# Feed-forward stage: experts before the shared layers, split expert input, 128-slot ranges, GpSimd splits the weights

## The chip, the cores and the metric

The kernel is written for one core of a Trainium2 chip. Times are device microseconds of that core; lower is better. Before the change three runs gave 1747.57, 1749.16 and 1749.61 us, median 1749.16 us. The rows below come from one further execution, recorded by the hardware profiler, which took 1754.52 us and has a span of 1752.9 us.

## The reference, cut to what matters

A graph network layer, a mixture of 16 experts, a graph attention layer and a second feed-forward run one after the other on 1250 rows of 512 values. Only the last is touched:

```python
flat = _layernorm(x)                       # applied to the residual stream x
mu, var = ...                              # a second norm on top, with ln_scale and ln_bias
flat = (flat - mu) * rsqrt(var + LN_EPS) * ln_scale + ln_bias
h_shared = _swiglu(flat @ shared_in_w.T)   # 512 -> 2 x 1024, silu(a) * b
out_shared = h_shared @ shared_out_w.T + shared_out_b
# router: the better of 2 groups, then 2 of its 4 experts, softmax weights
h_expert = _swiglu(flat @ expert_in_w.T)   # one input layer for all experts
for e in range(8):
    routed = routed + comb[:, e:e + 1] * (h_expert @ expert_out_weight[e].T)   # 1024 -> 512
x = x + out_shared + routed
```

Each row goes to two experts, 2500 row-expert pairs in all. On the inputs that the reference draws, the eight experts get 351, 358, 386, 601, 253, 199, 202 and 150 pairs.

## The kernel before, in words

The stage is `feedforward_stage` (from L1560). The rows lie in ten tiles of 125. Each engine has one instruction list, written out by hand; the order of the code is the order on the engine, and counting semaphores tie the lists together. Nothing is scheduled by a program.

1. Two norms per tile on VectorE (L1757 to L1784), with two square roots on ScalarE (L1904, L1907); GpSimd adds the shared bias to X (L1705). TensorE turns each tile (L1986) and multiplies by the gate weights (L2006).
2. Expert input layer, `expert_rows(m)` for m = 0 to 19, two for each tile: 8 products of type f32, 125x512 (L1998). ScalarE takes silu, VectorE multiplies (L1747). GpSimd scatters each finished tile to `f_rows_in` in HBM by indirect DMA, sorted by expert (L1716). VectorE works out the places in `Dispatch.vector` after m = 2 (its matmuls stand ahead of m = 5).
3. Shared input layer: 8 chunks j of the hidden width, three column spans of 500, 500 and 250 (L2039). Each factor is held as two fp32r parts, high and low, and each product is three matmuls: high by high, high by low, low by high.
4. Shared output layer: for each tile 8 products of type f32 (L2054), one for the biases (L2056), VectorE adds to X (L1875).
5. Expert output layer, a loop over experts and within it over groups of 256 sorted rows ("slots"), two halves of 128 each: SyncE loads a half (L1681), TensorE turns it (L2067, 8 turns), ScalarE and VectorE split it into high and low (L1956, L1867), TensorE makes 24 fp32r products of 128x512 (L2086). The weights of the next expert are loaded raw by a GpSimd DMA (L1723), and split by ScalarE (L1950) and VectorE (L1861). VectorE copies the result (L1888), ScalarE's queue stores it (L1976). Groups of an expert are rounded up to 256 rows.
6. When all is stored, GpSimd gathers the results of each tile by 20 indirect DMAs (L1735), VectorE adds them with their weights (L1896), and SyncE writes the output (L1691).

Early in the kernel, in `graph_stage`, SyncE clears a scratch area in HBM (L431).

## Time and profile before

| | |
|---|---|
| median of three runs | 1749.16 us (1747.57 to 1749.61) |
| profiled execution: time, span | 1754.52 us, 1752.9 us |
| busy: PE / DVE / ACT / POOL | 86% / 47% / 37% / 18% of the span |
| feed-forward stage | 1150.6 to 1752.9 us |

PE is TensorE, DVE VectorE, ACT ScalarE, POOL GpSimd, SP SyncE. An entry such as "L2086 PE MATMUL fbank<-WHIGH,SHIGH x208" is line, engine, operation, what is written from what, and how many. An f32 product is two MATMUL records, an fp32r product one. "PEld" is the load of the stationary operand, which runs beside the matmuls. A row's last bracket is how long the engine sat idle ahead of it and what ended the wait.

### The profile page before, as it was taken

To read this page: it belongs to the slowest core of one execution; us is meant where nothing else is said; L and a number is where in the kernel's file an instruction comes from. 1 tells how busy PE (TensorE), PEld (TensorE's weight loads), DVE (VectorE), ACT (ScalarE), POOL (GpSimd) and SP (SyncE) were. 2 spreads that over 40 slices of the span, in tenths; PEclk is the share of its full clock that TensorE was granted. 3 is DMA by queue.
4 is the path that set the end of the run, shared out by engine and by line. 5 is a ranking of instruction groups with operands and counts; after the bars stand their busy time and mean duration, and the time that the engine had idled before them with its cause. 6 is when DMAs were issued, how large, how long until landed. Compare 5 with 4: busy or idle time off the path is not lost. (4 is left out here: it accounts for less than half of the span.)

```text
span 1752.9 us, 22966 instructions
## 1 busy us (share of the span) xinstructions
PE 1502.3 (86%) x7344; PEld 1075.2 (61%) x7345; DVE 819.1 (47%) x1539; ACT 653.5 (37%) x1093; POOL 309.5 (18%) x349
## 2 busy tenths in 40 slices
PE   5886999669999738999999999839999999999970
PEld 3564554446667526788787878725446884488860
DVE  6987431872000455657656756656211211145453
ACT  0223220324555414757757757713111120123230
POOL 0000300314222733111111111121211000000015
PEclk9998999659999958999999999969999999999995
DMA  3000800126665730434433433462422101165656
GB/s 105 0 0 0 330 0 0 46 88 186 219 215 195 215 101 31 60 43 58 60 58 50 61 47 47 57 177 96 117 71 83 37 1 48 48 207 184 193 194 176
DMA packets 102635, 171.15 MB, mean 98 GB/s; under 512 B 22833, under 2 KB 45361, under 8 KB 102567
## 3 DMA queue, kind: packets, MB, share of 16 engines
q0 software_dynamic: 42464, 79.48, 20.7%
q1 hardware_dynamic: 56547, 83.96, 14.6%
q10 hardware_dynamic: 3556, 6.82, 1.0%
q8 instruction: 41, 0.67, 0.2%
q14 instruction: 27, 0.22, 0.0%
HBM read 99.69 MB, written 49.96 MB: 85 GB/s over the span
## 5 line engine op out<-in xcount | busy, mean ns | idle before, releaser
L1998 PE MATMUL fbank<-LATE,XT 128*125 128x512 f32 x320 | 143.2, 609 | 3.1 <-ACT XT L1911 2.0
L1356 DVE TENSOR_TENSOR PTL<-turn,PTH 125x1000 fp32r<-125x1000 f32 (+1 forms) x160 | 121.9, 804 | 38.4 <-ACT PTH L1432 37.8
L1290 POOL DMA_DIRECT2D X<-OUTS x80 | 67.7, 846 | 394.1 <-ACT OUTS L1419 311.2
L265 PE MATMUL pA<-hot_src,hot_dst 125*125 125x500 bf16 (+1 forms) x576 | 111.9, 353 | 22.2 <-DVE hot_src L222 22.2
L1335 DVE CUSTOM_DVE_ANT_0 PROB<-score,NM 125x1250 f32<-125x1250 f32 x80 | 116.5, 1456 | 18.0 <-PE score L1503 17.7
L1065 DVE SCALAR_TENSOR_TENSOR X<-RES,m_WEIGHT,X 125x512 f32<-125x512 f32 x40 | 29.8, 750 | 202.1 <-DMA RES<-m_rows_out,m_INDEX 202.1
L1432 ACT ACTIVATE PTH<-turn 125x1000 fp32r<-125x1000 f32 (+1 forms) x160 | 102.2, 691 | 50.3 <-PE turn L1538 50.0
L1173 PEld LDWEIGHTS mbank<-SLOTST,W 128*128 128x128 f32 x752 | 91.7, 195 | 40.9 <-issue 39.8
L1998 PEld LDWEIGHTS fbank<-LATE,XT 128*125 128x125 f32 x320 | 61.4, 193 | 81.4 <-issue 78.9
L1411 ACT ACTIVATE PROB<-PROB,TOP 125x1250 f32<-125x1250 f32 x80 | 107.2, 1340 | 11.0 <-DVE TOP L1335 10.1
L1538 PE MATMUL turn<-IDENT,PROB 125*125 125x125 f32 x800 | 105.2, 280 | 6.3 <-DVE PTL L1356 5.9
L265 PEld LDWEIGHTS pA<-hot_src,hot_dst 125*125 125x125 bf16 x576 | 73.0, 140 | 59.4 <-DVE hot_src L222 31.9
L1503 PE MATMUL score<-KHIGH,Q 128*125 128x500 f32 (+1 forms) x240 | 89.2, 372 | 20.6 <-DVE TOP L1335 16.2
L1538 PEld LDWEIGHTS turn<-IDENT,PROB 125*125 125x125 f32 x800 | 97.4, 193 | 14.6 <-issue 14.1
L1173 PE MATMUL mbank<-SLOTST,W 128*128 128x128 f32 x752 | 94.8, 280 | 13.3 <-issue 7.7
L222 DVE TENSOR_SCALAR hot_src<-nodes,src_e 125x1250 bf16<-125x1250 f16 x192 | 103.8, 541 | 0.0
L1527 PE MATMUL message<-PTH,VS 125*128 125x250 f32 x400 | 98.1, 282 | 0.0
L1527 PE MATMUL message<-PTL,VS 125*128 125x250 f32 x400 | 96.6, 279 | 0.0
L529 PE MATMUL gbank<-AT,XN 125*128 125x500 f32 (+1 forms) x240 | 86.7, 524 | 9.3 <-PEq L114 9.3
L1180 PE MATMUL mbank<-W,HID 128*128 128x512 f32 x188 | 89.4, 598 | 5.3 <-ACT HID L1109 5.1
L1956 ACT ACTIVATE SHIGH<-fbank 128x512 fp32r<-128x512 f32 x56 | 30.2, 593 | 163.1 <-PE fbank L2067 163.1
L1503 PE MATMUL score<-KLOW,Q 128*125 128x500 f32 (+1 forms) x240 | 82.7, 360 | 0.0
(354 smaller groups left out, 2847.1 us busy)
## 6 DMA issues: line engine op xcount, KB each, us to landing
X<-OUTS POOLq DMA_DIRECT2D x80, 250.0 KB, 3.9
WRAW<-out_w POOLq DMA_DIRECT2D x18, 1024.0 KB, 8.1
W<-w SPq DMA_DIRECT2D x32, 512.0 KB, 4.8
LATE<-f_rows_in SPq DMA_DIRECT2D x28, 512.0 KB, 4.2
m_rows_out<-BLANK SPq DMA_DIRECT2D x1, 14080.0 KB, 40.3
m_rows_out<-OUT SPq DMA_DIRECT2D x47, 256.0 KB, 3.5
f_rows_out<-LATE ACTq DMA_DIRECT2D x13, 512.0 KB, 5.9
LATE<-in_w SPq DMA_DIRECT2D x4, 1024.0 KB, 11.1
```

Of the source, the lines that this page charges most:

```text
L222: nc.vector.tensor_scalar(hot_src[:, s * N:(s + 1) * N], nodes[:, :], src_e[:, bass.ds(t + s, 1)], None, ALU.is_equal).then_inc(hot_ready, 1)
L265: last = nc.tensor.matmul(blocks5(out), hot_dst[:, s * TP:(s + 1) * TP], five(hot_src[:, s * N + c0:s * N + c0 + w]), start=opening and s ...
L1173: last = nc.tensor.matmul(hbank[h][:, 0:HALF_ROWS], W1[p][:, c, h * 128:(h + 1) * 128], SLOTST[:, c, :], start=c == 0, stop=c == DC - 1)
L1180: last = nc.tensor.matmul(ybank[0][:, :], HID[:, h, :], W2[p][:, h, :], start=h == 0, stop=h == HC - 1)
L1335: nc.vector.tensor_tensor_reduce(out=five(PROB[u % 3][:, :]), in0=blocks5(score[0:TP, 0:1280]), in1=five(k.NM[:, u % NT, :]), scale=1.0, s ...
L1356: nc.vector.tensor_tensor(pt_tiles(PTL, u, t0, n), turn_tiles(t0, n), pt_tiles(k.PTH, u, t0, n), ALU.subtract).then_inc(prob_low, 1)
L1411: nc.scalar.activation(PROB[u % 3][:, :], PROB[u % 3][:, :], ACT.Exp, bias=TOP[:, u:u + 1], scale=-1.0, accum_out=DEN[:, u:u + 1]).then_in ...
L1432: nc.scalar.activation(pt_tiles(k.PTH, u, t0, n), turn_tiles(t0, n), ACT.Copy).then_inc(prob_high, 1)
L1503: last = nc.tensor.matmul(blocks5(score[0:TP, col:col + w * 256 // 250]), Q[:, t * TP:(t + 1) * TP], five(K[:, c0:c0 + w]), start=part == ...
L1527: last = nc.tensor.matmul(message[:, 0:2 * TP], VS[:, q, h, :], P[p % 2][:, q, :], start=q == 0 and part == 0, stop=q == NT - 1 and part == 1)
L1538: last = nc.tensor.transpose(turn_tile(t), PROB[u % 3][:, t * TP:(t + 1) * TP], k.IDENT[0:TP, 0:TP])
L1998: last = nc.tensor.matmul(bank[2 * (m % 3) + s][0:TP, :], XT[:, c, t * TP:(t + 1) * TP], WEX[:, c, H2 * s + 512 * h:H2 * s + 512 * (h + 1) ...
```

## The change

- **Order.** After the norms: expert input layer, one chunk (j = 0) of the shared input layer, expert output layer, the other seven chunks, shared output layer. The gather of the experts' results and their adds stand beside the seven chunks. The last adds to X are now the shared ones.
- **Expert input layer** in split form: 12 fp32r matmuls where 4 f32 products stood. ScalarE and VectorE split the input weights (four pieces of 128x2048) and every turned tile within the norm phase.
- **Norms.** The second norm's statistics follow from the first's, so one square root and two passes over a tile stand for the two norms. The shared bias is now a row of ones in the bias product; GpSimd no longer adds it.
- **Ranges of 128 slots** for each expert (`Sorted`, already used by the first mixture, takes the place of `Dispatch`), loaded in two column halves q of 128x512. TensorE takes 12 matmuls of one half and turns the next half-tile in between. The ends of the experts' ranges are eight register loads ahead of the loop.
- **Weight split.** GpSimd splits the weights of experts 1 to 7 (copy, then subtract), where ScalarE and VectorE did; expert 0 is still theirs. ScalarE copies the result, SyncE stores it.
- **Clearing.** `f_rows_in` and `f_rows_out` are cleared in `graph_stage` too (15.2 and 7.1 MB by their shapes).

```diff
-                sp.wait_ge(blanked, 16)
+                for part in (k.f_rows_in[:, 0:D], k.f_rows_in[:, D:H2], k.f_rows_out):
+                    sp.dma_start(part.rearrange("(h p) c -> p h c", p=128),
+                                 BLANK[:, :].unsqueeze(1).to_broadcast([128, part.shape[0] // 128, D])).then_inc(blanked, 16)
...
+                def load_slots(g, q, row):
+                    sp.dma_start(SLOTS[:, q, :], rows_in[row, 512 * q:512 * (q + 1)]).then_inc(slots_in[q], 16)
+
...
+                with sp.Fori(0, total) as g:
+                    for q in range(2):
+                        sp.wait_ge(slots_turned[q], g + 2)
+                        load_slots(g + 2, q, bass.ds(128 * g + 256, 128))
+                    sp.wait_ge(y_copied, g + 3)
+                    sp.wait_ge(out_stored, 16 * g + 32)
+                    sp.dma_start(rows_out[bass.ds(128 * g, 128), :], OUT[:, bass.ds(g % 2, 1), :].rearrange("p o c -> p (o c)")).then_inc(out_stored, 16)
+                sp.dma_start(WSHARED[:, :, :], woutv[0]).then_inc(shared_in, 16)
+                for j in range(3, HC):
+                    sp.wait_ge(in_mm, 6 * (j - 1))
+                    load_win(j)
                 for t in range(NT):
...
+                for h in range(2):
+                    pool.wait_ge(w_low, h + 1)
+                    pool.dma_start(WRAW[:, half(h), :], woutv[2][:, half(h), :]).then_inc(raw_in[h], 16)
+                for e in range(1, R2):
+                    if e == 1:
+                        pool.wait_ge(ex_mm, 2 * ER)
+                    else:
+                        pool.wait_ge(y_mm, ends[e - 2])
+                        pool.sem_inc(passed, 1)
+                        pool.wait_ge(raw_in[h], 16 * (e + 1))
+                        pool.tensor_copy(WHIGH[e % 2][:, half(h), :], WRAW[:, half(h), :]).then_inc(w_high, 1)
+                        pool.wait_ge(w_high, 2 * e + h + 1)
+                        pool.tensor_tensor(WLOW[e % 2][:, half(h), :], WRAW[:, half(h), :], WHIGH[e % 2][:, half(h), :],
+                                           ALU.subtract).then_inc(w_low, 1)
+                        pool.wait_ge(w_low, 2 * e + h + 1)
+                        if e + 1 < R2:
+                            pool.dma_start(WRAW[:, half(h), :], woutv[e + 2][:, half(h), :]).then_inc(raw_in[h], 16)
+                pool.memset(CT, 1.0).then_inc(ones_done, 1)
+
+                pool.wait_ge(out_stored, 16 * ends[R2 - 1] + 32)
...
+                def low_rows(t):
+
+                    dve.wait_ge(x_high, t + 1)
+                    dve.wait_ge(logit_mm, t + 1)
+                    nc.vector.tensor_tensor(XLOW[:, :, t * TP:(t + 1) * TP], XT[:, :, t * TP:(t + 1) * TP],
+                                            XHIGH[:, :, t * TP:(t + 1) * TP], ALU.subtract).then_inc(x_low, 1)
...
+                        nc.vector.scalar_tensor_tensor(out=XN[:, t % ROWS, :], in0=k.X[:, t, :], scalar=k.MV[:, t, 0:1], in1=ROW[:, 0, :],
+                                                       op0=ALU.subtract, op1=ALU.mult).then_inc(centred, 1)
...
+                    if s in (3, 5):
+                        for i in (s - 3, s - 2):
+                            dve.wait_ge(wex_high, i + 1)
+                            nc.vector.tensor_tensor(piece(WEXLOW, *divmod(i, 2)), piece(WEX, *divmod(i, 2)), piece(WEXHIGH, *divmod(i, 2)),
+                                                    ALU.subtract).then_inc(wex_low, 1)
...
+                expert_rows(2)
+                D2.vector(nc, dve, Y[:, 0, :], Y[:, 1, :])
+                D2.weigh(nc, dve, vs, n[0])
...
+                with act.Fori(0, total) as g:
+                    for q in range(2):
+                        slots_high_part(g + 1, q)
+                    act.wait_ge(out_stored, 16 * g + 16)
+                    act.sem_inc(passed, 1)
+                    act.wait_ge(y_mm, g + 1)
+                    nc.scalar.activation(OUT[:, bass.ds(g % 2, 1), :], Y[:, bass.ds(g % 2, 1), :], ACT.Copy).then_inc(y_copied, 1)
...
+                        for part, (T, W) in enumerate(((XHIGH, WEXHIGH), (XLOW, WEXHIGH), (XHIGH, WEXLOW))):
+                            if m < HALF:
+                                pe.wait_ge(wex_low if part == 2 else wex_high, 2 * h + s + 1)
+                            for c in range(DC):
+                                last = nc.tensor.matmul(bank[2 * (m % 3) + s][0:TP, :], T[:, c, t * TP:(t + 1) * TP],
+                                                        W[:, c, H2 * s + 512 * h:H2 * s + 512 * (h + 1)],
+                                                        start=part == 0 and c == 0, stop=part == 2 and c == DC - 1)
...
+                for m in range(3, ER):
+                    if m == 6:
+                        D2.tensor(nc, pe, k, Y[:, 0, :], Y[:, 1, :])
...
+                shared_rows(0)
+                pe.wait_ge(hid_done, 3)
+
+                def turn_slots(g, q):
+
+                    pe.wait_ge(slots_in[q], 16 * g + 16)
+                    for c in range(HC // 2):
+                        last = nc.tensor.transpose(bank[q][:, c * 128:(c + 1) * 128], SLOTS[:, q, c * 128:(c + 1) * 128], k.IDENT[:, :])
+                    last.then_inc(slots_turned[q], 1)
...
+                for q in range(2):
+                    turn_slots(0, q)
+                ends = [0] + [end(pe, e) for e in range(R2)]
+                for e in range(R2):
+                    with pe.Fori(ends[e], ends[e + 1]) as g:
+                        pe.wait_ge(w_high, 2 * e + 2)
+                        pe.wait_ge(w_low, 2 * e + 2)
+                        pe.wait_ge(y_copied, g + 1)
+                        for q in range(2):
+                            pe.wait_ge(slots_high[q], g + 1)
+                            pe.wait_ge(slots_low[q], g + 1)
+                            for part, (rows, weights) in enumerate(((SHIGH, WHIGH[e % 2]), (SHIGH, WLOW[e % 2]), (SLOW, WHIGH[e % 2]))):
+                                for j in range(HC // 2 * q, HC // 2 * (q + 1)):
+                                    last = nc.tensor.matmul(Y[:, bass.ds(g % 2, 1), :], rows[:, j, :], weights[:, j, :],
+                                                            start=q == 0 and part == 0 and j == 0, stop=q == 1 and part == 2 and j == HC - 1)
+                            if q:
+                                last.then_inc(y_mm, 1)
+                            turn_slots(g + 1, q)
+
+                for j in range(1, HC):
+                    shared_rows(j)
+                pe.wait_ge(bias_in, 32)
                 pe.wait_ge(shared_in, 16)
                 pe.wait_ge(hid_done, 3 * HC)
```

On TensorE, where the expert output layer begins. In the kernel before it stands behind the shared output layer (L2054, L2056), and one turn of its loop is a group of 256 slots:

```order
L2054 MATMUL fbank<-WSHARED,HID 125x512 x8
L2056 MATMUL fbank<-EB,LATE 125x512
L2067 MATMUL fbank<-IDENT,LATE 128x128 x16
L2073 UNCONDITIONAL_BRANCH
L2073 ISA
L685 TENSOR_LOAD f_TABI
L685 ISA x2
L689 ISA
L689 TENSOR_LOAD f_TABI
```

In the changed kernel, the same place on TensorE, with L1965 the shared input layer and L1531 the load of one expert's end:

```order
L1965 MATMUL fbank<-XHIGH,WINLOW 128x250 x4
L1976 MATMUL fbank<-IDENT,SLOTS 128x128 x8
L1531 TENSOR_LOAD f_TABI
L1531 ISA x2
L1531 TENSOR_LOAD f_TABI
L1531 ISA x2
```

The loop now follows one chunk of the shared input layer, and eight loads stand between the first turns and the loop, where two stood.

On TensorE, one turn of that loop (half a group, in the kernel before):

```order
L2086 MATMUL fbank<-WHIGH,SHIGH 128x512 x8
L2086 MATMUL fbank<-WLOW,SHIGH 128x512 x8
L2086 MATMUL fbank<-WHIGH,SLOW 128x512 x8
L2065 ISA
L2067 MATMUL fbank<-IDENT,LATE 128x128 x8
```

and now a whole turn:

```order
L1992 MATMUL fy<-WHIGH,SHIGH 128x512 x4
L1992 MATMUL fy<-WLOW,SHIGH 128x512 x4
L1992 MATMUL fy<-WHIGH,SLOW 128x512 x4
L1974 ISA
L1976 MATMUL fbank<-IDENT,SLOTS 128x128 x4
L1992 MATMUL fy<-WHIGH,SHIGH 128x512 x4
L1992 MATMUL fy<-WLOW,SHIGH 128x512 x4
L1992 MATMUL fy<-WHIGH,SLOW 128x512 x4
L1976 MATMUL fbank<-IDENT,SLOTS 128x128 x4
```

The number of matmuls and turns for 128 slots is the same, 24 and 8; they are dealt out in two portions.

On GpSimd, behind the scatter (before; L1719 is a loop over the experts):

```order
L1716 DMA f_rows_in<-HIDN,f_INDEX 2500x1024 x20
L1719 UNCONDITIONAL_BRANCH
L1719 ISA
L1723 ISA
L1723 DMA WRAW<-out_w 128x4x512
```

and now, of seven like portions the first:

```order
L1606 DMA f_rows_in<-HIDN,f_INDEX 3712x1024 x20
L1611 DMA WRAW<-out_w 128x4x512 x2
L1620 CAST WHIGH<-WRAW 128x2048
L1622 TENSOR_TENSOR WLOW<-WRAW,WHIGH 128x2048
L1626 DMA WRAW<-out_w 128x4x512
L1620 CAST WHIGH<-WRAW 128x2048
L1622 TENSOR_TENSOR WLOW<-WRAW,WHIGH 128x2048
L1626 DMA WRAW<-out_w 128x4x512
```

GpSimd has two passes over each half of the weights, and the load of the next raw half is behind them in its list.

## Rows read from the trace of the kernel before

**Rows 1.** Busy time by stretch, feed-forward stage (length, PE, PEld, DVE, ACT, POOL, clock, DMA, GB/s)

```profile
1206.77:1224.00 17.23, 17.23 (x53) 8.05 (x54) 8.07 (x34) 5.24 (x8) 0.00 (x0) 0.87 0.33 125
1224.00:1327.20 103.20, 103.14 (x241) 44.83 (x240) 19.43 (x42) 13.35 (x23) 22.26 (x18) 1.00 0.32 90
...
1526.76:1703.00 176.24, 170.38 (x848) 141.72 (x848) 86.52 (x96) 58.50 (x70) 10.52 (x14) 0.99 0.61 196
```

**Rows 2.** Chain that ended last (start, us, what), from 1206 us

```profile
1224.03 103.12 PE fbank L1998 x240
...
1330.36 111.80 PE fbank L2039 x576
...
1524.93 1.06 PE fbank L2056 x2
...
1542.51 0.87 PE fbank L2067 x8
1543.38 5.47 PE fbank L2086 x24
```

**Rows 3.** VectorE in order of time, norm phase and the places

```profile
1173.77 0.69 DVE L1757 BATCH_NORM_STATS2 STATS<-X 125x6 f32<-125x512 f32 x1
...
1177.97 0.69 DVE L1757 BATCH_NORM_STATS2 STATS<-X 125x6 f32<-125x512 f32 x1
...
1198.36 0.99 DVE L1777 SCALAR_TENSOR_TENSOR HID<-HID,MV,ROW 125x512 f32<-125x512 f32 x1
...
1200.19 0.73 DVE L1777 SCALAR_TENSOR_TENSOR HID<-HID,MV,ROW 125x512 f32<-125x512 f32 x1
...
1224.17 0.17 DVE L649 COPY f_TOTAL<-fbank 125x8 f32<-125x8 f32 x1 [8.07 <-PE fbank L631]
```

**Rows 4.** GpSimd in order of time: the index wait, and ten adds

```profile
1228.23 1.28 POOL L1716 DMA_INDIRECT f_rows_in<-HIDN,f_INDEX  x1 [26.98 <-DVE f_INDEX L667]
662.25 12.30 POOL L1300 TENSOR_TENSOR X<-X,BFF 125x512 f32<-125x512 f32 x10
```

**Rows 5.** GpSimd's groups of instructions, shapes apart (busy us, mean ns)

```profile
L1297 POOL TENSOR_SCALAR WQK<-WQK 128x256 f32<-128x256 f32 x8 | 8.8, 1105 | 0.3 <-POOL X L1300 0.2 <-POOL BQK L1284 0.2
...
L1723 POOL DMA_DIRECT2D WRAW<-out_w x14 | 10.6, 759 | 332.0 <-DVE WLOW L1861 326.9 <-issue 5.2
...
L1696 POOL MEMSET HID<- 128x1024 f32 x1 | 1.0, 952 | 7.7 <-POOLq L1256 7.7
```

**Rows 6.** DMA issues from 1130 us (KB each, median us to landing)

```profile
WRAW<-out_w POOLq DMA_DIRECT2D x18, 1024.0 KB, 8.1
WIN<-in_w SPq DMA_DIRECT2D x16, 256.0 KB, 3.1
f_rows_in<-HIDN,f_INDEX POOLq DMA_INDIRECT x20, 9.2
```

**Rows 7.** Slot loads, line L1681: landing

```profile
DMA to landing us min/median/max: 3.2/4.2/8.4
```

**Rows 8.** Register loads on TensorE's queue, line L685

```profile
L685 PEldq FUSED_REGOPS  x12: 51/151/168, 1527.4 to 1684.0; - x12
L685 PEldq TENSOR_LOAD <-f_TABI x8: 299/304/308, 1527.1 to 1683.7; - x8
```

**Rows 9.** SyncE in order of time, and the clearing's landing

```profile
329.19 21.45 SPq L436 DMA_DIRECT2D m_rows<-XN  x10
m_rows_out<-BLANK SPq DMA_DIRECT2D x1, 14080.0 KB, 40.3
```

**Rows 10.** VectorE's last instruction

```profile
1746.50 0.75 DVE L1896 SCALAR_TENSOR_TENSOR X<-LATE,f_WEIGHT,X 125x512 f32<-125x512 f32 x1 [0.33 <-DMA LATE<-f_rows_out,f_INDEX]
```

**Rows 11.** Groups of instructions from 1200 us that split operands

```profile
L1861 DVE TENSOR_TENSOR WLOW<-WRAW,WHIGH 128x2048 fp32r<-128x2048 f32 x18 | 40.7, 2290 | 38.4 <-ACT WHIGH L1950 38.4
L1867 DVE TENSOR_TENSOR SLOW<-fbank,SHIGH 128x512 fp32r<-128x512 f32 x56 | 35.9, 684 | 15.2 <-ACT SHIGH L1956 15.2
L1950 ACT ACTIVATE WHIGH<-WRAW 128x2048 fp32r<-128x2048 f32 x18 | 33.8, 1910 | 33.1 <-issue 24.1 <-DMA WRAW<-out_w 9.0
```

More of the change, by code:

```diff
@@ L437, in _ @@
                 sp.wait_ge(rows_stored, 16 * NT)
+                sp.wait_ge(blanked, 64)
             @block.vector
@@ L1646, in feedforward_stage, with end @@
         woutv = d["out_w"].rearrange("e (j p) f -> e p j f", p=128)
+        piece = lambda w, h, q: w[:, :, H2 * q + 512 * h:H2 * q + 512 * (h + 1)]
+        def end(engine, e):
+            return engine.value_load(D2.TABI[0:1, 2, e:e + 1], min_val=e + 1, max_val=HM)
         with nc.Block() as block:
@@ L1784, in _ @@
+                    if s in (3, 5):
[3 more added lines that the diff above has]
+                                                    ALU.subtract).then_inc(wex_low, 1)
+                    if s >= 3:
+                        low_rows(s - 3)
+                for m in range(2):
                     expert_rows(m)
@@ L1845, in chunk_low, with weights_low @@
                                             ALU.subtract).then_inc(win_low, 1)
-                chunk_low(0)
-                m = 0
-                for j in range(HC):
-                    for c0, w in SPANS:
+                def weights_low(e):
+                    for h in range(2):
+                        dve.wait_ge(w_high, 2 * e + h + 1)
+                        nc.vector.tensor_tensor(WLOW[e % 2][:, half(h), :], WRAW[:, half(h), :], WHIGH[e % 2][:, half(h), :], ALU.subtract).then_inc(w_low, 1)
@@ L1892, in _, with add_back @@
+                for q in range(2):
+                    slots_low_part(0, q)
+                dve.wait_ge(D2.table_done, 1)
+                total = D2.total(dve)
+                with dve.Fori(0, total) as g:
+                    for q in range(2):
+                        slots_low_part(g + 1, q)
+                def add_back(n):
                     t, r = divmod(n, TOP2)
@@ new lines, in _, with chunk_high @@
+                    if s in (3, 5):
+                        h = s // 2 - 1
+                        act.wait_ge(wex_in[h], 32)
+                        for q in range(2):
+                            nc.scalar.activation(piece(WEXHIGH, h, q), piece(WEX, h, q), ACT.Copy).then_inc(wex_high, 1)
+                def chunk_high(j):
+                    act.wait_ge(win_in[j % 2], 32 * (j // 2 + 1))
+                    nc.scalar.activation(WINHIGH[j % 2][:, :, :, :], WIN[j % 2][:, :, :, :], ACT.Copy).then_inc(win_high, 1)
@@ L1915, in _ @@
+                for m in range(ER):
+                    if m == 2:
                         act.wait_ge(vs, 8)
@@ L1930, in _ @@
[L1930 to L1941 removed]
+                    if m == 10:
+                        chunk_high(0)
+                        chunk_high(1)
@@ new lines, in _, with slots_high_part @@
+                act.wait_ge(ex_mm, 2 * ER)
+                weights_high(0)
+                shared_rows(0)
+                def slots_high_part(g, q):
+                    act.wait_ge(slots_turned[q], g + 1)
+                    nc.scalar.activation(SHIGH[:, half(q), :], bank[q][:, :].rearrange("p (c n) -> p c n", n=128), ACT.Copy).then_inc(slots_high[q], 1)
+                for i in range(RING):
+                    act.wait_ge(sent[i], 16 * TOP2 * len(range(i, NT, RING)))
+                for q in range(2):
+                    slots_high_part(0, q)
@@ L2073, in _ @@
[L2073 to L2089 removed]
+                        nc.tensor.matmul(bank[2 + t % 4][0:TP, :], HID(j, t * TP, TP), WSHARED[:, j, :], start=j == 0, stop=False)
```

560 lines of the change are left out of this document (187 added, 373 removed).

## Prediction

> **What bounds the kernel now.** I read the busy time by stretch first, to see which engine fills the feed-forward stage. TensorE does: it is busy all but 0.1 us of the expert input layer from 1224 us, and 170.4 of the 176.2 us of the expert output layer; GpSimd has 10.5 us of work there [rows 1]. Next comes the chain that ended last, which is TensorE piece after piece: 240 records for 15 units of the expert input layer in 103.1 us, 111.8 us for the shared input layer, the shared output layer with its count turns until 1526.0, then 24 products in 5.47 and 8 turns in 0.87 us for each 128 slots [rows 2]. Behind the loop's end at 1703 TensorE does nothing more: the gather and its adds last until VectorE's last instruction ends at 1747.25, and the last store until 1752.9 [rows 1, 10]. So what shortens TensorE's list shortens the time, and so does work under which the 50 us at the end can hide.
>
> **The clearing.** SyncE's first clear is 14.1 MB in 40.3 us. 22.3 MB more take 64 us at that rate and follow it on the queue from 216 us, so they end near 280; the next SyncE work is at 329 [rows 9]. Cost 0, and 15 us if that cover were gone and the queue ran at half the rate.
>
> **Norm phase.** Before, one tile is 4.2 us of VectorE (1173.77 to 1177.97, rows 3), in which five instructions are a full pass over 512 columns. Two of the five go and the tile split comes in: four of five, 3.4 us, 34 us for ten tiles. Four splits of 128x2048 come in at 2.29 us each [rows 11]: 43 us against 42. ScalarE's halves of those splits, 4 x 1.91 us, stand behind the input weights' arrival and behind turned tiles in its list, so VectorE may wait for them, mainly in the second pair, which is queued behind tile 3's turn and so behind TensorE's unit m = 0. On the other side the bias rows and small tables no longer hold up the first tile. I take 0: unit m = 3 begins at 1206.8 as before. Bounds: 8 us earlier, 8 later.
>
> Here a rule speaks. With GpSimd's adds running, VectorE's two-input instruction takes 0.99 us, without them 0.73 [rows 3]. The Trainium skill, SBUF — State Buffer, "SBUF: two separate sides", says that VectorE with two SBUF inputs and a GpSimd operation that reads SBUF exclude each other on a shared port pair. The trace agrees in the norm phase. The weight split on GpSimd would by this rule meet no lock in the loop, where VectorE's subtract reads one operand from PSUM; if it locked nevertheless, see the slower rival.
>
> **Expert input layer.** Before, a unit of 8 f32 products is 16 records of 0.43 us, 6.87 us. Now it is 24 fp32r products, the kind of which 24 take 5.47 us in rows 2. 17 units from 1206.8: 93.0 us. The first two ran at a granted clock of 0.87 and cost 17.2 us instead of 13.7 with the count matmuls of 1.3 us among them [rows 1]; I add 2.4 for the clock and 1.3 for the count. The count now stands ahead of m = 6 and not of m = 5. Unit 6 needs VectorE's product of unit 3, which VectorE has queued behind working out the places: that took from 1224.17 to 1228.23 [rows 3, 4] and has some 20 steps now for 17. Before, unit 5 ran beside it; now nothing does: a stall of 5 us. End: 1206.8 + 93.0 + 2.4 + 1.3 + 5 = 1308.5, against 1327.2.
>
> **One shared chunk** of eight: 111.8 / 8 = 14.0 us, until 1322.5. Under it the last scatter: VectorE's last product at 1309.8, two issues of 1.3 us and waits, landing 9.2 us later [rows 4, 6], 1322; then the slot loads, 4.2 us [rows 7], 1326. TensorE turns them, and its queue then makes eight register loads, each 0.30 us and two operations of 0.15 [rows 8]: 4.8 us. First product at 1331. So this seam costs 8.5 us; its bounds are 3 (scatter lands early, loads overlap the turns) and 12.
>
> **Expert output layer.** Rounding the reference's pairs per expert up to 256 makes 13 groups, 26 halves; rounding to 128 gives 3, 3, 4, 5, 2, 2, 2, 2, which is 23. 23 x 6.34 = 145.8 us. VectorE's part for a half-tile (0.68 us, rows 11) and ScalarE's ahead of it, about as long, have 3.2 us of TensorE's work to hide under. A slot load has from its turn until the next, 6.34 less 0.4 of turns, 5.9 us. Loads of twice the size landed in 4.2 us, once in 8.4 [rows 7], a 256 KB one in 3.1 [rows 6]: cost 0, at the worst 8.4 + 0.3 - 5.9 = 2.8 us in each of 23, 64 us.
>
> GpSimd's split of one half of an expert's weights: the subtract is four times a 512-column add, of which ten took 12.30 us [rows 4]: 4.9 us. A copy to fp32r isn't in the trace. From below: a memset of 1024 columns, 0.95 us, twice, 1.9. From above: the tensor-scalar of 256 columns, mean 1.1, at most 1.19 us, eight times, 9.5 [rows 5]. It reads one operand where the add reads two and the memset none, so I take the middle of 1.9 and 4.9: 3.4. With the next load's issue (0.76, rows 5) and three waits (0.3) a half costs 9.35 us and an expert 18.7; bounds 15.7 and 30.9. The raw load, 8.1 us [rows 6], hides under the other half's split.
>
> An expert may be split from when the last but one is done. Experts 0 to 3 keep TensorE busy for 19, 19, 25 and 32 us, which covers 18.7. Expert 4 lasts 12.7, so 5, 6 and 7 each come 6.0 us late: 18 us. End: 1331 + 145.8 + 18 = 1494.8. In the kernel before the same stretch was 176.2 us.
>
> The Trainium skill, GPSIMD Engine Reference, "3.1 Elementwise — side-by-side cycle accounting", gives 4497 ns for a 2048-column add, and the section "4.1 Engine selection" calls one-input operations roughly line rate. By that, estimated from this page, a copy would be near 1.8 us, and the three stalls together 9 us less than I take.
>
> **Seven shared chunks**, 97.8 us, to 1592.6. Gather (20 issues of 1.3 us, in the first half of it) and adds lie beside; so do the chunk loads, 3.1 us of the 14 that each chunk lasts. **Shared output** from the end of the chunks to its last product, 1526.0 - 1442.2 = 83.8 before; the counts' copy to SBUF now lies beside the first products, 83.0: to 1675.6. **Tail:** an add of 0.75 us and the last store, 5.65 (1752.9 - 1747.25): 1682.0.
>
> **Sum.** 1752.9 - 1682.0 = 71 us less. The profiled execution, 1754.5 us, is 5 above the median of 1749.2, so I take the difference off the median: 1678 us. Of the 71 us, 50 - 6 come from the tail, 19 from the expert input, 19 from three halves less, 5 from the old stalls (11.4 in 176.2) less 18 from new ones, and 8.5 are paid at the seam.
>
> **The rivals.**
> - *GpSimd's copy is as slow as its tensor-scalar* (9.5 us). Then splits of 30.9 us stand in a row from about 1320, when the first raw weights land: 1320 + 7 x 30.9 + 12.7 = 1549 instead of 1495. Time 1732. For it: rows 5 has no faster one-input operation; against: the memset, and that short rows carry fixed costs.
> - *Slot loads come late* beside 1 MB weight loads. At half of the worst, 1.4 us in each of 23: 32 us, 1710. For it: the 8.4 in rows 7; against: the median, and half the size.
> - *The copy is near the memset's rate.* The splits cost 9 us less; with the seam's lower bound, 1665.
> - *Slower than before:* GpSimd and VectorE block each other, or the copy is slower still, so that the seven splits set the whole loop. Break-even is 1320 + 7P + 12.7 = 1495 + 71, P = 33.3 us for an expert, or 10.7 us for each copy. That is above every row here. At P = 38 the time is 1782.
>
> **How the numbers follow.** Forecast with the fast copy and seam and norm bounds about it, 1660 to 1692: 0.68 (0.40 around 1678, 0.28 toward 1665). Slow copy or something between, 1695 to 1735: 0.15. Slot loads late, 1690 to 1710: 0.10. Slower: 0.04. Something better than my lower bounds, under 1655: 0.03. The range 1655 to 1703 leaves out the slow copy's upper part, the slower case and the last one. 0.2% (3.5 us) is about what a measurement can tell from no change; so faster 0.95, same 0.01, slower 0.04.
>
> **What would show it.** In the changed kernel's profile: 24 products of the expert input in 5.5 us; TensorE idle 5 us ahead of unit 6, waiting for VectorE; 23 stores of results; in the loop TensorE waits only ahead of experts 5, 6 and 7, for GpSimd's subtract, about 6 us each; GpSimd's copy near 3.4 and its subtract near 4.9 us; no wait of TensorE on a slot load; the gather done before the chunks are; and a tail of 6 us behind the last product. Waits on slot loads in most turns, a copy over 5 us, or unit 3 later than 1215 would make me wrong.

## The result

The changed kernel takes 1691.61 us, the median of four runs (1687.23 to 1695.83), against 1749.38 for the kernel before on the same chip (four runs, 1747.57 to 1751.38): a ratio of 0.967, 95% interval 0.9635 to 0.9704, 58 us less. In later rounds on one chip five runs gave 1689.4 and nine of the kernel before 1746.9: ratio 0.968 (0.9654 to 0.9698). 1678 was predicted, with a range of 1655 to 1703. The sign and the range hold; some 13 us of the gain aren't there, and they are the subject of what follows.

The profiled run of the changed kernel is the slowest of its four (1695.83 us) and has a span of 1694.1 us. The head and part 1 of the profile's page:

```profile
span 1694.1 us, 22935 instructions
PE 1469.3 (87%) x7400; PEld 1098.4 (65%) x7401; DVE 754.6 (45%) x1453; ACT 637.6 (38%) x1085; POOL 387.7 (23%) x368
```

The stage cut at the places of the prediction's sum, one row for each stretch (columns as in rows 1: length, PE, PEld, DVE, ACT, POOL, granted clock, DMA share, GB/s), for the changed kernel:

```profile
1153.00:1216.00 63.00, 42.34 (x192) 35.90 (x192) 38.49 (x66) 24.91 (x39) 3.26 (x13) 0.66 0.40 126
1216.00:1321.00 105.00, 99.32 (x430) 79.20 (x431) 25.09 (x71) 14.59 (x24) 21.24 (x18) 0.95 0.32 88
1321.00:1348.40 27.40, 15.54 (x81) 13.11 (x79) 8.17 (x8) 6.21 (x7) 14.98 (x9) 0.84 0.58 183
1348.40:1505.10 156.70, 150.30 (x735) 123.25 (x736) 31.12 (x45) 37.67 (x67) 91.80 (x37) 0.98 0.58 191
1505.40:1606.20 100.80, 98.09 (x505) 84.26 (x503) 31.12 (x43) 17.56 (x29) 28.23 (x20) 0.98 0.38 104
1606.20:1694.10 87.90, 82.14 (x190) 32.88 (x190) 10.20 (x15) 1.30 (x3) 0.00 (x0) 0.98 0.10 29
```

They are the norm phase; 17 units of the expert input layer; the first shared chunk with the seam; the expert loop; seven shared chunks; shared output with the tail. In each of the first five TensorE isn't full. The table sets them beside the prediction's sum. With the bounds taken from the chain of waits:

| Stretch | predicted, us | measured, us | difference |
|---|---|---|---|
| stage start (VectorE's first norm record) | 1150.67 | 1153.32 | +2.7 |
| norm phase, to unit 3 | 56.1 | 62.8 | +6.7 |
| 17 units | 101.7 | 104.7 | +3.0 |
| shared chunk and seam, to the first product | 22.5 | 27.5 | +5.0 |
| expert loop | 163.8 | 157.1 | -6.7 |
| seven chunks | 97.8 | 100.7 | +2.9 |
| shared output | 83.0 | 82.8 | -0.2 |
| tail | 6.4 | 5.1 | -1.3 |
| sum | | | +12.1 |

1682.0 + 12.1 = 1694.1. The stage start isn't the change's: in the profiled runs of kernels that differ only behind it, it lies between 1145.1 and 1153.3. So the runs below are compared by their stretches, and by the stage's length: from VectorE's first norm record to the end of the span, 540.8 us in this run. The changed kernel profiled again has 543.9, so in a single run a difference of 3 us of the whole stage says nothing; single stretches that an edit doesn't touch repeat within 2.

### The profile page after: what moved, and what is told of

Same layout as the page of the kernel before. It is cut to its first block and busy times, and to the rows that moved or that the text cites. A ratio compares the mean times of both kernels' runs of the same rounds, so it can differ in the third digit from the quotient of the medians.

```text
span 1694.1 us, 22935 instructions
## 1 busy us (share of the span) xinstructions
PE 1469.3 (87%) x7400; PEld 1098.4 (65%) x7401; DVE 754.6 (45%) x1453; ACT 637.6 (38%) x1085; POOL 387.7 (23%) x368
## 5 line engine op out<-in xcount | busy, mean ns | idle before, releaser
L1056 PE MATMUL mbank<-SLOTST,W 128*128 128x128 f32 x752 | 96.5, 283 | 17.1 <-issue 10.9
L1294 ACT ACTIVATE PROB<-PROB,TOP 125x1250 f32<-125x1250 f32 x80 | 107.2, 1340 | 10.9 <-DVE TOP L1218 10.1
L1780 DVE TENSOR_TENSOR SLOW<-fbank,SHIGH 128x512 fp32r<-128x512 f32 x48 | 33.2, 692 | 138.5 <-ACT SHIGH L1873 138.5
L532 PEld LDWEIGHTS gbank<-AT,XN 125*128 125x128 f32 x240 | 46.3, 194 | 49.6 <-issue 47.9
## 6 DMA issues: line engine op xcount, KB each, us to landing
f_rows_out<-BLANK SPq DMA_DIRECT2D x1, 6912.0 KB, 46.2
```

What stands on the lines that cost most here:

```text
L532: last = nc.tensor.matmul(bank[g % 6][:, 0:w], k.XN[:, s, c * 128:(c + 1) * 128], k.AT[:, s, c0:c0 + w], start=s == 0, stop=s == NT - 1)
L1056: last = nc.tensor.matmul(hbank[h][:, 0:HALF_ROWS], W1[p][:, c, h * 128:(h + 1) * 128], SLOTST[:, c, :], start=c == 0, stop=c == DC - 1)
L1294: nc.scalar.activation(PROB[u % 3][:, :], PROB[u % 3][:, :], ACT.Exp, bias=TOP[:, u:u + 1], scale=-1.0, accum_out=DEN[:, u:u + 1]).then_in ...
```

## The experiments

Each kernel but the one without the gather is the changed kernel with the edit shown; "..." in a cut of code or of a view stands for lines left out. The first seven were measured once each, so they are read by their stretches.

### The stall ahead of unit 6

The chain of waits of the changed kernel (start, us, what) around the count; behind the third line stand 19 more short VectorE pieces:

```profile
1216.16 18.86 PE fbank L1921 x72
1235.02 0.26 PE fy L629 x10
1235.37 0.18 DVE f_TOTAL L649
...
1240.54 0.70 DVE HIDN L1652
...
1241.37 79.46 PE fbank L1921 x336
```

Three units, then no product until VectorE has worked out the places and, queued behind them, made the product of unit 3 that unit 6 needs. TensorE's own row says 5.52 us:

```profile
1241.37 2.04 PE L1921 MATMUL fbank<-WEXHIGH,XHIGH 128*125 128x512 f32 x4 [5.52 <-DVE HIDN L1652]
```

```diff
-                    if m == 6:
+                    if m == 5:
                         D2.tensor(nc, pe, k, Y[:, 0, :], Y[:, 1, :])
```

> The changed kernel with one edit: the count matmuls stand ahead of unit m = 5 of the expert input layer, not ahead of m = 6. Theory: the 5.5 us in which TensorE waits for VectorE ahead of unit 6 go, because unit 5 now runs beside VectorE's work on the places; the stretch from unit 3 to the first shared chunk, 104.5 us in the changed kernel, becomes 99, and the time falls by 5 us. Rival: the selection that the count needs is not ready, and the wait only moves to unit 5: 104.5 us as before.

Measured: 1682.8 us, stage 533.9 (6.9 less). Its chain:

```profile
1210.02 13.21 PE fbank L1921 x48
...
1224.07 83.71 PE fbank L1921 x360
```

No stall: 97.8 us for the 17 units instead of 104.7. That is 6.9 us, more than the 5.5 of the wait. With the stall the products take 98.3 us (18.86 and 79.46), without it 96.9 (13.21 and 83.71; the last fifteen units 5.58 each), 1.4 us less. Where these 1.4 us lie, the granted clock says (changed kernel, columns as above: the last 4 us of the pause, the first 4 behind it, all the rest):

```profile
1237.37:1241.37 4.00, 0.00 (x0) 0.03 (x1) 3.62 (x13) 0.05 (x1) 0.00 (x0) 0.50 0.00 0
1241.37:1245.37 4.00, 4.00 (x12) 3.18 (x13) 1.14 (x2) 0.55 (x1) 2.49 (x2) 0.65 0.13 24
1245.37:1320.83 75.46, 75.46 (x327) 60.28 (x326) 11.21 (x15) 10.27 (x16) 18.75 (x16) 1.00 0.44 122
```

At the end of the pause the clock is at its lower level (0.50, which is 1.2 GHz); in the first 4 us behind it TensorE makes 12 products, where 4 us of the full clock (2.4 GHz) hold 19; from then on it is at 1.00. So the loss lies in the first unit behind the pause and isn't spread over the others. In the seven profiles that have this stall the fourteen units behind it take 79.5 to 81.0 us, where fourteen at 5.58 would be 78.1. This pause is paid once as idle time and once more as slow products right behind it.

### The stall in the second of the seven chunks

Chain of the changed kernel:

```profile
1505.47 13.77 PE fbank L1965 x72
...
1519.67 10.22 DMA WIN<-in_w
...
1532.87 73.34 PE fbank L1965 x384
```

The chunk load, 256 KB, is issued when TensorE has made a chunk; it should have 13.7 us, and such a load landed in 3.1 before [rows 6]. Here it landed after 10.2. SyncE had issued the shared output weights at 1507.50, 2 MB on the same queue, and these took 13.7 us:

```profile
WSHARED<-out_w SPq DMA_DIRECT2D x1, 2048.0 KB, 13.7
WIN<-in_w SPq DMA_DIRECT2D x2, 256.0 KB, 8.0
```

```diff
-                sp.dma_start(WSHARED[:, :, :], woutv[0]).then_inc(shared_in, 16)
                 for j in range(3, HC):
                     sp.wait_ge(in_mm, 6 * (j - 1))
                     load_win(j)
+                sp.dma_start(WSHARED[:, :, :], woutv[0]).then_inc(shared_in, 16)
```

> The changed kernel with one edit: SyncE loads the 2 MB of shared output weights behind all loads of the shared input chunks, not ahead of chunk 3's. Theory: that load is what made chunk 3's 256 KB take 10.2 us; without it ahead the seven chunks, 100.7 us in the changed kernel, take 97 and the time falls by 4 us. Rival: the gather's traffic slows the chunk loads, and the stall stays: 100.7 us.

Measured: 1681.4 us, stage 534.0. The chunks are one piece of the chain:

```profile
1495.56 96.20 PE fbank L1965 x504
```

96.2 instead of 100.7: 4.5 us, and the product of the last chunk still finds its weights. The rest of the 6.8 us by which this stage is shorter isn't the edit's: 1.8 of it stand in the norm phase (61.0 us in this run), which the edit doesn't touch. The rival was the gather's traffic; the gather still runs beside the chunks here, and the stall is gone. So the place of the 2 MB load ahead of the small ones is the cause. How it holds up a load that is issued 12 us after it, less than 2 us before it lands itself (1507.50 + 13.7 = 1521.2), no run shows.

### The seam

The profile's page gives the first product of the expert loop to GpSimd's copy; the same product's row in TensorE's timeline, and the turns ahead of it:

```profile
1342.07 1.94 PE L1976 MATMUL fbank<-IDENT,SLOTS 128*128 128x128 f32 x8 [7.51 <-DMA SLOTS<-f_rows_in]
1348.37 2.07 PE L1992 MATMUL fy<-WHIGH,SHIGH 128*128 128x512 f32 x4 [4.35 <-POOL WHIGH L1620]
```

But expert 0's weights, which it reads, are split by ScalarE and VectorE, long before, and between the two rows TensorE's queue makes its eight register loads:

```profile
L1531 PEldq TENSOR_LOAD <-f_TABI x8: 295/301/312, 1342.4 to 1347.0; - x8
```

From 1342.4 to 1347.6 with the two operations behind each. GpSimd's copy ended at 1347.99, 0.4 us ahead of the product. To tell the two apart the loads are made ahead of the shared chunk, where the table has long been written:

```diff
+                pe.wait_ge(D2.table_done, 1)
+                ends = [0] + [end(pe, e) for e in range(R2)]
                 shared_rows(0)
...
-                ends = [0] + [end(pe, e) for e in range(R2)]
```

> The changed kernel with one edit: TensorE's queue loads the eight ends of the experts' ranges ahead of the first shared chunk, not between the first turns and the loop. Theory: these loads (4.9 us from the first to the last in the changed kernel) are what the first product waits for; it then comes 2.5 us after the first turn's start instead of 6.3, so 3.8 us less. Rival, which is what the chain of waits names: the first product waits for GpSimd's copy of expert 1's weights, so nothing changes (6.3 us).

Measured: 1688.2 us, stage 538.2. The chain from the last scatter on:

```profile
1319.79 12.42 DMA f_rows_in<-HIDN,f_INDEX
...
1332.29 6.08 DMA SLOTS<-f_rows_in
...
1338.51 1.10 PE fbank L1978 x4
...
1340.34 0.70 DVE SLOW L1780
...
1341.34 3.69 PE fy L1993 x8
```

2.8 us from turn to product, where 6.3 stood, and the releaser is now VectorE's split of the slots. GpSimd's second copy, the one that the page named, ends here at 1344.46, 3 us after the product has begun. The register loads were the wait. The gain of 3.4 us at the seam is visible in the stretch (24.98 to 21.55 us from the second scatter's issue to the first product). The stage is only 2.6 us shorter, because the units, which the edit doesn't touch, took 106.1 us here for 104.7; the loop took 155.9 for 157.1. The chain also shows what the rest of the seam is made of: 12.4 us for the last scatter and 6.1 for the first slots.

### The input weights' second half

TensorE waits 23.8 us in four pieces in the norm phase, for VectorE, most of it ahead of the first tile. VectorE's own waits tell more; the changed kernel:

```profile
DVE XLOW L1659 <- PE fy L1930: 8.8, 3, 5.6
DVE WEXLOW L1686 <- ACT WEXHIGH L1829: 7.6, 2, 5.8
DVE XN L1675 <- DMA ROW<-ln_bias: 7.1, 1, 7.1
```

and the kernel before, in its norm phase (engine, line, what it waits for: us, times, longest):

```profile
DVE RSTD L1776 <- DMA EB<-expert_out_b: 5.6, 1, 5.6
DVE HIDN L1747 <- ACT SILU L1920: 4.2, 1, 4.2
DVE RSTD L1763 <- ACT STD L1904: 1.7, 2, 1.0
```

VectorE has 38.5 us of work where it had 42.2, and waits 23.5 us where it waited 11.5. The longest wait for TensorE's gate products (L1930) is 5.6 us, and no edit below is aimed at it. Of the 7.6 us for ScalarE's split 5.8 belong to the second pair. ScalarE has it at s = 5 (s counts the steps of the norm loop), behind the turn of tile 3, whose place in TensorE's list is behind unit 0. At s = 4 it stands one turn earlier:

```diff
-                    if s in (3, 5):
-                        h = s // 2 - 1
+                    if s in (3, 4):
+                        h = s - 3
                         act.wait_ge(wex_in[h], 32)
```

> The changed kernel with one edit: ScalarE splits the second half of the expert input weights one tile earlier, ahead of its wait for the turn of tile 3. Theory: VectorE's 5.8 us wait for that split goes, and unit 3, which begins 62.8 us after the stage's first instruction, begins 5 us sooner. Rival: the second half of the weights lands no sooner, or VectorE then waits for TensorE's gates instead: unit 3 begins where it did.

Measured: 1683.7 us, stage 533.6. Unit 3 begins 57.5 us after the stage's start instead of 62.8. VectorE's waits:

```profile
DVE XLOW L1659 <- PE fy L1930: 8.9, 5, 2.9
DVE XN L1675 <- DMA ROW<-ln_bias: 7.4, 1, 7.4
DVE WEXLOW L1686 <- ACT WEXHIGH L1829: 1.8, 1, 1.8
```

The wait for the second pair is gone and the other two are as they were; 5.3 us of the phase, where the theory had 5.

### The expert input layer in f32 again

This takes out both the split of the products and the split of the input weights in the norm phase; the low parts of the rows are made beside the units; the reordering and all the rest stay.

```diff
-                        for part, (T, W) in enumerate(((XHIGH, WEXHIGH), (XLOW, WEXHIGH), (XHIGH, WEXLOW))):
...
+                        for c in range(DC):
+                            last = nc.tensor.matmul(bank[2 * (m % 3) + s][0:TP, :], XT[:, c, t * TP:(t + 1) * TP],
+                                                    WEX[:, c, H2 * s + 512 * h:H2 * s + 512 * (h + 1)], start=c == 0, stop=c == DC - 1)
```

> The changed kernel with the expert input layer as 8 f32 products again; the input weights are not split, and the rows' low parts are made beside the units. Theory: a unit costs 6.87 us for 5.56, 22 us more over 17 units, while the norm phase is up to 9 us shorter because VectorE's and ScalarE's splits of the input weights are gone: 13 us slower in all. Rival 1: the norm phase gives nothing back (it waits for TensorE's gates and for loads): 22 us slower. Rival 2: it gives all back, no difference.

Measured: 1705.5 us, stage 555.4, 14.6 longer. Unit 3 begins 55.9 us after the stage's start, 6.9 earlier, with no split of the weights ahead of it, and the units take 128.7 us instead of 104.7:

```profile
1204.28 23.06 PE fbank L1909 x48
...
1233.67 99.27 PE fbank L1909 x224
```

So the split form gains 24.0 us in the units and pays 6.9 in the norm phase, net 17.1; the stall ahead of unit 6 is in both. (The stage differs by 14.6 only: in this run the seven chunks took 98.8 us for 100.7 and the loop 156.7 for 157.1.) The payment is the term that the prediction had at nought.

### GpSimd's subtract twice

```diff
...
+                        pool.tensor_tensor(WLOW[e % 2][:, half(h), :], WRAW[:, half(h), :], WHIGH[e % 2][:, half(h), :],
+                                           ALU.subtract).then_inc(twice, 1)
+                        pool.wait_ge(twice, 2 * e + h - 1)
                         pool.tensor_tensor(WLOW[e % 2][:, half(h), :], WRAW[:, half(h), :], WHIGH[e % 2][:, half(h), :],
                                            ALU.subtract).then_inc(w_low, 1)
```

> The changed kernel with GpSimd's subtract done twice for each half of an expert's weights. Theory: the expert output loop is close to GpSimd's pace and not far above it; an expert's split goes from 15.3 to 25.1 us, experts 2, 5, 6 and 7 come 5, 12, 12 and 12 us late, and the loop, 156.7 us in the changed kernel, takes 188. Rival: GpSimd has ample slack and the loop's 10 us of waits come from slot loads: the loop stays under 165 us.

Measured: 1729.9 us; loop 192.6 instead of 157.1. GpSimd's rows, one half of an expert's weights:

```profile
1463.81 1.90 POOL L1621 CAST WHIGH<-WRAW 128x2048 fp32r<-128x2048 f32 x1
1465.78 4.49 POOL L1623 TENSOR_TENSOR WLOW<-WRAW,WHIGH 128x2048 fp32r<-128x2048 f32 x1
1470.35 4.49 POOL L1626 TENSOR_TENSOR WLOW<-WRAW,WHIGH 128x2048 fp32r<-128x2048 f32 x1
```

and TensorE's waits for them in the whole loop (us, times, longest), where the changed kernel has 5.6 in three:

```profile
PE fy L1996 <- POOL WLOW L1626: 32.3, 4, 10.9
```

They are 4.6 us ahead of expert 2 and 10.9, 8.5 and 8.3 ahead of experts 5, 6 and 7: at the places that were expected, where 5 and three times 12 had been put. An expert's split is 24.4 us here and 15.3 in the changed kernel. So GpSimd's pace sets the end of the loop: 64 us more work on GpSimd (14 x 4.6) made the loop 35.5 us longer; the rest of it lay under TensorE's work. Of the 35.5, the waits are 26.7. The others lie mostly in TensorE itself, which is busy 160.3 us for the same products (150.3 before), at a granted clock of 0.89 over the loop (0.98 before): here too pauses are followed by slow products.

```profile
1346.70:1539.30 192.60, 160.27 (x737) 130.88 (x738) 31.14 (x45) 37.68 (x67) 155.34 (x53) 0.89 0.47 157
```

### The kernel before, without gather and adds

This is the kernel before with the 20 gathers (L1735) and the 20 adds (L1896) left out, so it computes less: the routed part never reaches X. It asks how much of the 50 us behind TensorE's last product [rows 10] was theirs.

```diff
-                for n in range(NT * TOP2):
-                    t, r = divmod(n, TOP2)
...
-                    pool.indirect_dma_start(RES[:, n % BACK, :], None, rows_out[0:N * TOP2, :],
-                                            bass.IndirectOffsetOnAxis(D2.INDEX[:, r, t:t + 1], 0)).then_inc(back_in[n % BACK], 16)
...
-                    sp.wait_ge(back_added, TOP2 * (t + 1))
+                    sp.wait_ge(shared_added, t + 1)
```

> The kernel before without the last gather and its adds; the routed experts' results are left out of the output. Theory: the stretch behind TensorE's last product, 50.9 us, falls to about 6, so 44 us less: this is all that hiding the gather can give. Rival: part of that stretch is the stores of the results and of the output, and only 35 us go.

Measured: 1728.0 us, 22 us less than the 1749.85 beside it, half of what was expected, and less than the rival's 35 too. SyncE's timeline of this kernel, the loop's last slot loads and then:

```profile
1680.63 6.68 SPq L1686 DMA_DIRECT2D LATE<-f_rows_in  x2
1700.49 15.16 SPq L1691 DMA_DIRECT2D out<-X  x10
```

All ten stores of the result, 250 KB each, stand in SyncE's list behind the loop, so none goes out before 1700.5, though each X tile had been ready for long. Their issues take 15.2 us and the last lands at 1726.2: 25.8 us behind TensorE's last record, against 50 in the kernel before. So of the 50 us the gather and its adds account for 24; without them the stores alone still take 26, and in the kernel before most of the stores ran beside the gather. The changed kernel takes away both: the gather lies beside the seven chunks (issued from 1510.86 to 1587), and of the stores only the last stands behind a product (VectorE's last add to X starts at 1689.04, the span ends at 1694.1).

Leaving out the gather alone gave half of it.

### The small loads ahead of the weights

```diff
+                sp.dma_start(GW[:, :, :], ...).then_inc(gate_in, 16)
+                sp.dma_start(GB[:, :], ...).then_inc(gate_in, 16)
+                sp.wait_ge(scale_in, 32)
+                sp.wait_ge(gate_in, 32)
                 for h in range(HALF):
                     for q in range(2):
                         c0 = H2 * q + 512 * h
```

> The two loads of the norm's scale and bias and the two of the gate stand ahead of the input weights on SyncE's queue, and the first weight load waits until these four have landed. Theory: in the changed kernel VectorE waits 7.1 us ahead of its first full pass for a 250 KB row load that lands 8.5 us after its issue because 1 MB loads run beside it; alone such a load lands in 3 to 4 us, so the first pass begins about 5 us after the stage's start instead of 8.8. The weights then start about 4 us later and their split is waited for instead. Expect unit 3 at 60 to 62 us after the stage's start (62.8 before): 1 to 3 us less in all. Rival: the wait is hidden behind the weights' arrival, which ScalarE's split and so unit 3 follow: unit 3 at 64 to 67, 1 to 4 us more.

Measured: 1690.0 us (four runs, 1685.2 to 1693.9) beside 1689.4 of the changed kernel: no difference. Unit 3 begins 63.3 us after the stage's start, as in the profile of the changed kernel that was taken beside it. VectorE's first two waits:

```profile
1157.46 0.75 DVE L1676 SCALAR_TENSOR_TENSOR XN<-X,MV,ROW 125x512 f32<-125x512 f32 x1 [5.85 <-DMA ROW<-ln_bias]
...
1167.56 4.49 DVE L1687 TENSOR_TENSOR WEXLOW<-WEX,WEXHIGH 128x2048 fp32r<-128x2048 f32 x2 [3.85 <-ACT WEXHIGH L1830]
```

The row of 512 values that is spread over 125 partitions landed 7.26 us after its issue (1150.20 to 1157.46) ahead of all large weight loads, against 8.5 before: the premise of the theory, 3 to 4 us, was wrong, and the little that it gained went to the weights (3.85 instead of 1.77). Neither the theory's 1 to 3 us less nor the rival's 1 to 4 more is measured; what makes the small load slow wasn't tried.

### Four edits together, and five

> Four of the edits at once: the count ahead of m = 5, the 2 MB load behind the chunk loads, the register loads ahead of the shared chunk, and the input split at s = 3 and 4. If they are independent, stage by stage: norm phase 57.5 us, units 97.8, seam 3 less, chunks 4.5 less, together 19 us less than the changed kernel in profile (stage of 522 us from first VectorE record to the end of the span). Part of what the seam gives may go to the wait for GpSimd's splits (its chain starts with the weights' load and not with the first product), so 16 to 20. Median 1672 to 1676. Rival: the edits overlap, as all feed the same GpSimd chain: 10 less or under, 1682.

> The four edits and the small loads ahead of the weights. By the theory of the small loads 1 to 3 us less than with the four edits alone; by its rival 1 to 4 us more.

> The changed kernel itself, for a comparison on the same chip: 1688 to 1696 us, and the stages of its profile as long as before: norm phase 62.8, units 104.5, loop 156.7, chunks 100.7 us.

On one chip, five rounds each: the changed kernel 1689.4 us (1687.8 to 1695.2), four edits 1670.1 (1668.0 to 1672.6), five edits 1669.3 (1668.1 to 1675.6), the kernel before 1746.9. Four edits against the kernel before: ratio 0.956 (0.9542 to 0.9579); against the changed kernel 19.3 us less, and no run of the one within 15 us of any of the other. The fifth edit adds nothing that can be told. The stretches of the kernel with four edits, to be read against those at the top:

```profile
1148.20:1205.60 57.40, 38.32 (x193) 32.88 (x193) 38.73 (x66) 25.09 (x39) 3.25 (x13) 0.71 0.44 138
1205.60:1303.50 97.90, 97.90 (x428) 77.66 (x428) 24.86 (x69) 14.29 (x23) 21.25 (x18) 0.98 0.35 95
1303.50:1327.60 24.10, 16.00 (x82) 13.54 (x81) 7.91 (x8) 6.47 (x7) 11.92 (x6) 0.90 0.56 184
1327.60:1484.20 156.60, 150.70 (x737) 123.65 (x738) 31.54 (x46) 37.71 (x67) 94.91 (x40) 0.98 0.58 195
1484.20:1580.40 96.20, 96.20 (x505) 82.80 (x503) 31.21 (x43) 17.57 (x29) 27.99 (x20) 1.00 0.39 109
1580.40:1668.30 87.90, 82.17 (x191) 32.88 (x190) 10.20 (x15) 1.30 (x3) 0.00 (x0) 1.00 0.10 29
```

With the bounds from the chain: 5.4 us less in the norm phase, 6.8 in the units, 3.5 at the seam, 0.4 in the loop, 4.5 in the chunks: 20.6 of the whole stage's 20.7. TensorE is now busy through the units and through the chunks. What is left idle is 19 us in the norm phase, 8 at the seam and some 6 in the loop. The second profile of the changed kernel gives the same stretches as the first within 1.1 us (63.3, 105.7, 27.9, 158.2, 100.9, 87.9), so each of these differences but that of the loop is outside what its two runs differ by.

## Why the prediction came out as it did

The frame held: TensorE's list sets the time, and the tail, the split products and the loop give the three large gains (44.8, 15.7 and 19.1 us). What missed is the size of single terms, in both directions. Step by step:

- **Clearing: right.** The last clear is issued at 228.93 and lands 46.2 us later, at 275 where 280 was forecast; the next work of SyncE is at 331.23 as it was at 329.19 [rows 9].
- **Norm phase: the step failed.** Nought was taken, with 8 us on either side; it is +6.7, near the upper bound. Unit 3 began at 1216.16, and "later than 1215" was one of the prediction's own signs of being wrong; 2.7 us of that are the later start of the stage. The work was overestimated (38.5 us of VectorE, not 43) and the waits weren't counted: 23.5 us instead of 11.5. The wait for ScalarE's second pair was named in the text and given no price; removing it gave 5.3 us. The sentence that small loads would no longer hold up the first tile was wrong too: 7.1 us for the bias row now, 5.6 for another small load before.
- **Units: the stall right, two small terms missed.** 5 us of stall forecast, 5.52 measured and shown by the moved count. The difference of 3.0 us comes mostly from two other terms: a unit takes 5.58 us at full clock and not the 5.47 that rows 2 have for 24 products of the expert output (1.9 us in 17), and the pause costs 1.4 us more in slow products behind it. (The 2.4 us for the clock should by their own row be 2.2: 17.2 - 13.7 - 1.3; 2.1 came.)
- **Seam: a term mis-sized.** 8.5 forecast with bounds of 3 and 12, 13.7 measured (27.5 less the chunk's 13.8), outside the bounds. From the last unit's end to the last scatter's landing 13.5 us were forecast and 15.0 came; to the first turn 4 and 6.2; from there to the product 5 and 6.3. The scatter's landing took 12.4 us from its issue and not 9.2, the median; it cost only 1.5, since the prediction had let the 9.2 begin behind both issues. The register loads were seen and nearly put right (4.8 us forecast, 5.2 in the queue, 3.4 of them gained by moving them). Medians were taken for two transfers whose longest landings on record were 13.3 and 8.4. Both landings had 1 MB weight loads beside them, but no run shows that these are what made them long.
- **Loop: a term mis-sized in the other direction.** GpSimd's copy was taken as 3.4 us, the middle of 1.9 and 4.9; it is 1.90, the bound from the memset [rows 5]. The subtract was forecast at 4.9 and is 4.6. An expert's split is 15.3 us, not 18.7, and the waits ahead of experts 5, 6 and 7 are 5.6 us in three, not 18. 46 portions of 12 products and 4 turns at 3.19 us are 146.7; the first 12 products, behind the seam's pause, take 2.6 us more than the others (5.33 for 2.76), and what is left, some 2 us, lies in the other waits and products: 146.7 + 5.6 + 5 = 157. The rival with the copy at the memset's rate was right about the copy, and put its gain at 9 us; the three waits came out 12.4 us shorter. The slow copy, late slot loads and blocked engines didn't occur.
- **Seven chunks: a term that wasn't there.** The 2 MB load ahead of the chunk loads on SyncE's queue stands in the diff ahead of the prediction, and the chunk loads were taken as hidden by a landing of 3.1 us. The stretch came out 2.9 us longer than forecast, and 4.5 shorter once that load was moved.
- **Shared output: right** (82.8 for 83.0), tail 5.1 for 6.4, gather hidden.

The prediction's breakdown of its 71 us doesn't add up: its parts give 60.5. The old stalls of the loop, which are gone, are 11.4 us, as it says itself, and not 5, and 3.2 us between the two input layers of the kernel before (1327.2 to 1330.4) are left out. The time of 1682.0 was added up apart from this and isn't touched by it.

The mis-sized terms had both signs. Without the 6.7 us that the loop gave back, the sum would have missed by 19 and not by 12, and the time would be near 1698: still inside the range, but outside the 1660 to 1692 on which the prediction put most of its chance, and in which 1691.6 only just lies. That much is luck.

Two rules on which the prediction drew can be set beside the rows. In the norm phase no GpSimd add runs any more, and VectorE's first full pass takes 0.72 to 0.75 us in all ten tiles, where it took 0.99 with the adds [rows 3]. The Trainium skill, SBUF — State Buffer, "SBUF: two separate sides", says that a VectorE instruction with two SBUF inputs and a GpSimd operation that reads SBUF can't hold the shared ports at one time; the trace agrees. In the loop VectorE's split of the slots, with one operand from PSUM, took 0.69 us in all of its 48, while GpSimd was busy for more than half of the loop (91.8 of 156.7 us): no lock is seen there, as the prediction had it. GpSimd's subtract of 2048 columns took 4.60 us and its copy 1.90. The Trainium skill, GPSIMD Engine Reference, "3.1 Elementwise — side-by-side cycle accounting", has 4497 ns for such an add, and the section "4.1 Engine selection" calls one-input operations roughly line rate, which had made 1.8 us by an estimate from that page; the trace agrees with both, and the sum by it would have been nearer in this stretch, and further off in the whole.

## What to carry to other kernels

When work moves off the path and the busy engine gets less to do, look at what its queue now runs into: the 20 us that four edits gave back all come from positions in a list, and none from a cheaper instruction (a count one unit too late, a weight split one turn too late, register loads between a turn and a product, a 2 MB load ahead of 256 KB ones). Price a transfer at a seam by the slowest landing in the trace as well as by the median. When a pause of the busy engine goes, look at the granted clock behind it too: it gives back more than its length. And where one unknown operation lies between two bounds, as the copy did between the memset and the add, try both ends in the sum: here the lower one was right, and the middle made the forecast 9 us longer.

## What the runs showed of the hardware

- A GpSimd copy of 128x2048 f32 to fp32r takes 1.90 us, the subtract 4.60 (14 of each, 1.89 to 1.92 and 4.51 to 4.62).
- A 256 KB load issued 12 us behind a 2 MB load on one queue landed after 10.2 us, where 3.1 is the median; with the 2 MB load behind them, ten such loads had a median of 3.1.
- A broadcast of a 512-value row to 125 partitions landed after 7.3 us ahead of all large weight loads, 8.5 with 1 MB loads right behind it.
- At the end of a pause of 5.5 us in an otherwise full TensorE the granted clock was 0.50; over the first 4 us behind it 0.65, with 12 products for 19, and 1.00 from then on. Two runs of the norm phase at clocks of 0.66 and 0.71 (the changed kernel, and that with the input split at s = 4) had 42.3 and 38.3 us of TensorE time for the same instructions. With four waits of 4.6 to 10.9 us in it, the loop took 160.3 us of TensorE time at 0.89, and 150.3 at 0.98 with three waits of 1.7 to 2.2.
- Eight loads of a value from SBUF into registers on TensorE's queue, 0.30 us each and 5.2 us with the two operations behind each, held up the product behind them.
- A releaser on a page of the profile can be a coincidence: an instruction of GpSimd that ended 0.4 us ahead of a product was named, while the register loads on TensorE's own queue were the wait.
